# Two-layer graph network: VectorE's operands moved into a PSUM bank, and one buffer of edge weights instead of two

### Which function is being tuned?

```python
h = relu(layernorm(x))                                   # layer 0
s, v = h[:, :32] @ lin1_s, einsum('nui,uw->nwi', h[:, 32:], lin1_v)   # scaled
w0, w1, w2, w3 = split(silu(edge_attr_8 @ fc1) @ fc2)    # 32 columns each, scaled
se, ve, es, ev = s[src], v[src], edge_attr_4[:, :1], edge_attr_4[:, 1:4]
mid = [w0*se*es, w3*(ve . ev)/sqrt(3), (w1*se) x ev, (w2*es) x ve]
x = x + segment_sum(mid, dst) @ lin2                     # scaled
h = relu(layernorm(x))                                   # layer 1
coef = w_comp[edge_type_32]                              # 8 per edge
msg = edge_weight1 * sum_b (h[src] @ weight[b]) * coef[:, b]
out = x + relu(segment_sum(msg, dst) + bias)
```

### What does the change do?

One PSUM bank, number 3, is kept for VectorE: the numbers 0 to 20 (`iota_w`), both one-hots, and the source row of the pair that is picked next. `source_columns` copies the source row there once per pair and makes one comparison per half instead of 12 or 13; `node_id` is widened to 128 equal columns, and node numbers from the middle up are shifted by one on both sides. The bank is paid for by one buffer of edge weights (banks 4 and 5) in layer 0, and one bank of coefficients in layer 1. So `edge_weights` waits for the products of the chunk before, and stands behind the hidden layer and the pick. A second round of `split` at the start of layer 0 is left out.

```diff
+        VECTOR_BANK = 3
+        source_words = psum[0:NB, VECTOR_BANK, 0:128]
+        sources = source_words.bitcast(FP16)
+        iota_w = psum[:, VECTOR_BANK, 128:128 + WIN]
+        onehot = psum[:, VECTOR_BANK, 160:160 + 2 * TILES * WIN].rearrange("p (s t w) -> p s t w", s=2, t=TILES)
+        W_BANK = 4
...
-        node_id = sb("node_id", [NB, BLOCKS], FP32)
+        node_id = sb("node_id", [NB, BLOCKS, 128], FP16)
...
             def source_columns(p, u, n, r):
-                sources = src_b[0:NB, bass.ds(u * 256, 256)].rearrange("p (s e) -> p s e", s=2)
                 first, end = PICK_HALVES[n]
-                for b in range(first, end):
-                    last = nc.vector.tensor_scalar(is_src[:, b, :].rearrange("p (s e) -> p s e", s=2), sources,
-                                                   node_id[:, b:b + 1], None, ALU.is_equal)
-                last.then_inc(p.is_src_done, 1)
+                if n == 0:
+                    nc.vector.tensor_copy(source_words, src_b[0:NB, bass.ds(u * 256, 256)].bitcast(FP32))                        .then_inc(p.sources_in, 1)
+                dve.wait_ge(p.sources_in, before + 1)
+                nodes = node_id[:, first:end, :].unsqueeze(2).broadcast_to([NB, end - first, 2, 128])
+                nc.vector.tensor_tensor(
+                    is_src[:, first:end, :].rearrange("p b (s e) -> p b s e", s=2),
+                    sources.rearrange("p (s e) -> p s e", s=2).unsqueeze(1).broadcast_to([NB, end - first, 2, 128]),
+                    nodes, ALU.is_equal).then_inc(p.is_src_done, 1)
...
             def edge_pass0(r):
                 if isinstance(r, int):
-                    for g in range(GROUPS):
-                        split(n0, g)
+                    dve.wait_ge(t0_rows, 2 * GROUPS)
+                    fill_vector_bank(p0)
                 edges0(0, 0, 0, 0, 0, r, free=False)
...
             def edges1(i, s, m, r, free=True):
-                cf = psum[:, 1 + 2 * s, 0:TILES * BASES].rearrange("p (t b) -> p t b", b=BASES)
+                cf = psum[:, 1, 0:TILES * BASES].rearrange("p (t b) -> p t b", b=BASES)
...
             def edge_weights(i, s, r, free):
                 pe.wait_ge(silu_done, chunks_done(i, r))
                 if free:
-                    pe.wait_ge(prod_done, chunks_done(i - 2, r))
+                    pe.wait_ge(prod_done, chunks_done(i - 1, r))
...
                 def even(m, picks=True):
                     turn_attributes(m * 2 + 1, 1, m, r)
-                    edge_weights(m * 2, 0, r, True)
                     turn_sums(m * 2 - 2, r)
                     hidden(m * 2 + 1, 1, r)
                     if picks:
                         for n in range(2):
                             pick(p0, m + 1, n, 0, PICK_AT, r, (0, 256, picks_before(p0, m + 1, r)))
+                    edge_weights(m * 2, 0, r, True)
                     sums0(m * 2 - 1, 1, r, True, m + 1 if picks else None)
                 def odd(m, q=None, loads=1, picked_pair=None):
                     turn_attributes(m * 2 + 2, 0, m + 1, r, loads)
-                    edge_weights(m * 2 + 1, 1, r, True)
                     turn_sums(m * 2 - 1, r)
...
                     hidden(m * 2 + 2, 0, r)
                     if q is not None:
                         outputs(p0, COEF, lin2, q, r)
+                    edge_weights(m * 2 + 1, 1, r, True)
                     sums0(m * 2, 0, r, True)
...
-            def coefficients(i, s, r):
+            def coefficients(i, s, r, free=True):
                 pe.wait_ge(typ1_done, chunks_done(i, r))
+                if free:
+                    pe.wait_ge(coef_done, chunks_done(i - 1, r))
                 for h in range(H):
-                    last = nc.tensor.matmul(psum[:, 1 + 2 * s, 32 * h:32 * (h + 1)],
+                    last = nc.tensor.matmul(psum[:, 1, 32 * h:32 * (h + 1)],
```

More of the change, by code:

```diff
@@ L64 @@
 PICK_SCALE = 4096.0
-MID_NODE = NODES // 2
+MID_BLOCK = BLOCKS // 2
+MID_NODE = MID_BLOCK * NB
 PICK_HALVES = ((0, 13), (13, BLOCKS))
@@ L109, in gnn_two_layers @@
         iota_i = sb("iota_i", [128, WIN], I32)
-        iota_w = sb("iota_w", [128, WIN], FP32)
         rel_i = sb("rel_i", [128, 1], I32)
@@ L140, in gnn_two_layers @@
         table_16 = sb("table_16", [NB, BLOCKS, 2, FEAT], FP16)
-        node_id = sb("node_id", [NB, BLOCKS], FP32)
+        node_id = sb("node_id", [NB, BLOCKS, 128], FP16)
         node_i = sb("node_i", [NB, BLOCKS], I32)
         src_16 = sb("src_16", [CHUNKS, 128], FP16)
+        src_c = sb("src_c", [CHUNKS, 128], FP32)
+        upper = sb("upper", [CHUNKS, 128], FP32)
         src_b = sb("src_b", [128, CHUNKS * 128], FP16)
@@ L171, in gnn_two_layers @@
         hid = sb("hid", [128, 2, TILES // 2, 128], FP32)
-        onehot = sb("onehot", [128, 2, TILES, WIN], FP32)
         prod = sb("prod", [128, 2, TILES, 256], FP32)
@@ L195, in gnn_two_layers @@
         psum = ctx.enter_context(nc.psum_tensor("psum", [128, 8, 512], FP32))
+        VECTOR_BANK = 3
[3 more added lines that the diff above has]
+        onehot = psum[:, VECTOR_BANK, 160:160 + 2 * TILES * WIN].rearrange("p (s t w) -> p s t w", s=2, t=TILES)
+        assert 160 + 2 * TILES * WIN <= 512 and WIN <= 32
+        W_BANK = 4
         w_in = sem("w_in")
@@ L265, in __init__ @@
                 self.pick_done = sem(f"pick_done{n}")
+                self.iota_in = sem(f"iota_in{n}")
+                self.sources_in = sem(f"sources_in{n}")
                 self.pickT_copied = sem(f"pickT_copied{n}")
@@ L401, in _ @@
                     store_table0(1)
-            sp.wait_ge(src16_ready, 1)
+            sp.wait_ge(src16_ready, 3)
             sp.dma_start(src_row.rearrange("(c e) -> c e", e=128), src_16[:, :]).then_inc(src16_out, 16)
@@ L496, in _ @@
             nc.gpsimd.memset(lin2[:, :, :], 0.0).then_inc(const, 1)
-            nc.gpsimd.tensor_scalar(src_16[:, :], src_f[:, HALF + K - 1:CHUNK:K], float(-MID_NODE), None,
-                                    ALU.add).then_inc(src16_ready, 1)
-            nc.gpsimd.iota(node_i[:, :], pattern=[[NB, BLOCKS]], base=-MID_NODE, channel_multiplier=1).then_inc(cast, 1)
+            picked_src = src_f[:, HALF + K - 1:CHUNK:K]
+            nc.gpsimd.tensor_scalar(upper[:, :], picked_src, float(MID_NODE), None, ALU.is_ge).then_inc(src16_ready, 1)
+            nc.gpsimd.tensor_scalar(src_c[:, :], picked_src, float(-MID_NODE), None, ALU.add).then_inc(src16_ready, 1)
+            pool.wait_ge(src16_ready, 2)
+            nc.gpsimd.tensor_tensor(src_16[:, :], src_c[:, :], upper[:, :], ALU.add).then_inc(src16_ready, 1)
+            nc.gpsimd.iota(node_i[:, 0:MID_BLOCK], pattern=[[NB, MID_BLOCK]], base=-MID_NODE,
+                           channel_multiplier=1).then_inc(cast, 1)
+            nc.gpsimd.iota(node_i[:, MID_BLOCK:BLOCKS], pattern=[[NB, BLOCKS - MID_BLOCK]], base=1,
+                           channel_multiplier=1).then_inc(cast, 1)
             pool.wait_ge(et_in, 32)
@@ L528, in gather_pass0 @@
                 gather(p0, table0, LAST, 0, TILES, r)
-            pool.wait_ge(cast, 3)
+            pool.wait_ge(cast, 4)
             pool.wait_ge(n0.stored[0], MOVED * 3)
@@ L845, in _ @@
             copy_hT(GROUPS - 2)
-            dve.wait_ge(cast, 2)
-            nc.vector.tensor_copy(node_id[:, :], node_i[:, :]).then_inc(consts_f, 1)
             dve.wait_ge(const, 8)
-            nc.vector.tensor_copy(iota_w[:, :], iota_i[:, :]).then_inc(consts_f, 1)
             nc.vector.tensor_copy(rel_id[:, :], rel_i[:, :]).then_inc(consts_f, 1)
@@ L894, in _, with fill_vector_bank @@
             nc.vector.tensor_scalar_add(narrow[0:1, :], narrow[0:1, :], 0.0).then_inc(tables, 1)
+            def fill_vector_bank(p):
+                nc.vector.tensor_copy(iota_w, iota_i[:, :]).then_inc(p.iota_in, 1)
+                dve.wait_ge(p.iota_in, 1)
             def one_hot(p, i, s, r, free):
@@ L902, in one_hot @@
                 nc.vector.tensor_tensor(onehot[:, s, :, :], rel.broadcast_to([128, TILES, WIN]),
-                                        iota_w[:, :].unsqueeze(1).broadcast_to([128, TILES, WIN]),
+                                        iota_w.unsqueeze(1).broadcast_to([128, TILES, WIN]),
                                         ALU.is_equal).then_inc(p.onehot, 1)
@@ L956, in edges0 @@
                 dve.wait_ge(p0.gathered[k], tiles_in0(k, q, r))
-                w = psum[:, 2 + 2 * s:4 + 2 * s, :].rearrange("p b (t f) -> p (b t) f", f=128)
+                w = psum[:, W_BANK:W_BANK + 2, :].rearrange("p b (t f) -> p (b t) f", f=128)
                 w = w.rearrange("p t (j u) -> p t j u", u=MUL)
@@ L977, in edge_pass0 @@
                 edges0(1, 1, 0, 1, 0, r, free=False)
+                if isinstance(r, int):
+                    dve.wait_ge(cast, 3)
+                    nc.vector.tensor_copy(node_id[:, :, :], node_i[:, :].unsqueeze(2).broadcast_to([NB, BLOCKS, 128]))\
+                        .then_inc(consts_f, 1)
+                    dve.wait_ge(consts_f, 3)
```

(10 more changed lines are left out.)

### What did one profiled run look like?

One profiled execution on the slowest core, in us unless ns is written; L12 is line 12 of the kernel. 1 busy time (PEld: TensorE's weight loads), 2 busy tenths in 40 slices (PEclk: granted clock), 3 DMA queues, 4 the chain that ended last, 5 costly groups with the idle time before them and its releaser, 6 DMA issues.

```text
span 1985.9 us, 41331 instructions
## 1 busy us (share of the span) xinstructions
PE 1685.1 (85%) x13836; PEld 1470.3 (74%) x13836; DVE 1211.0 (61%) x4011; ACT 346.1 (17%) x1210; POOL 1470.0 (74%) x1451
## 2 busy tenths in 40 slices
PE   4999999999999999996488888878888878887885
PEld 4788878888888888885377777767777767776775
DVE  5767676677676766764465555555556555565552
ACT  5122222222222222221301011010111101101011
POOL 5777777777777777777177777777777777777773
PEclk8999999999999999997688989899898998989986
DMA  6222222222222222222111111111111111111112
GB/s 195 58 58 57 56 56 55 56 56 57 56 56 56 57 57 56 58 56 57 48 49 47 48 49 48 48 48 48 50 49 47 48 48 49 48 48 48 48 50 59
DMA packets 116442, 110.98 MB, mean 56 GB/s; under 512 B 79430, under 2 KB 93082, under 8 KB 116270
## 3 DMA queue, kind: packets, MB, share of 16 engines
q0 software_dynamic: 45568, 93.41, 17.8%
q1 hardware_dynamic: 70830, 17.01, 4.1%
HBM read 105.49 MB, written 4.83 MB: 56 GB/s over the span
## 4 chain that ended last, share of the span: by engine, by line
POOL 69%; issue 23%; PE 2%; DMA 2%; DVE 1%; POOLq 1%; ACT 1%; SPq 0%; DVEq 0%; ACTq 0%
POOL got L512 69%; PE psum L1373 1%; DMA got<-table,idx_c 1%; PE psum L1203 1%; DMA table<-rows_out 0%; DMA xs<-in_x 0%; DVE stats L813 0%; ACT hn L569 0%; DVE is_src L938 0%; PE psum L1337 0%; POOLq L509 0%; DVE xs L1033 0%; DVEq L917 0%; PE psum L1247 0%; POOLq L510 0%
## 5 line engine op out<-in xcount | busy, mean ns | idle before, releaser
L512 POOL DMA_INDIRECT got<-table,idx_c x1424 | 1455.0, 1022 | 480.2 <-issue 431.9
L1203 PE MATMUL psum<-is_src,table 125*128 125x256 f16 x4800 | 560.4, 276 | 7.7 <-DVE is_src L938 7.7
L1203 PEld LDWEIGHTS psum<-is_src,table 125*128 125x128 f16 x4800 | 472.6, 100 | 73.8 <-issue 8.1
L938 DVE TENSOR_SCALAR is_src<-src_b,node_id 125x256 f16 (+1 forms) x2400 | 492.2, 294 | 0.0
L1373 PE MATMUL psum<-oc,got 128*128 128x168 f32 x1416 | 288.8, 368 | 169.5 <-DMA got<-table,idx_c 169.5
L1373 PEld LDWEIGHTS psum<-oc,got 128*128 128x128 f32 x1416 | 261.0, 234 | 182.5 <-issue 164.0
L966 DVE TENSOR_TENSOR prod<-psum,got 128x512 f32<-128x512 f32 x404 | 250.4, 681 | 175.6 <-DMA got<-table,idx_c 175.3
L1218 PE MATMUL psum<-prod,oc 128*64 128x128 f32 x1616 | 202.8, 280 | 5.7 <-DVE prod L966 5.2
L1220 PE MATMUL psum<-prod,oc 128*63 128x128 f32 x1616 | 202.8, 280 | 0.0
L1186 PE MATMUL psum<-fc_bd,hid 128*128 128x256 f32 x808 | 196.1, 387 | 0.3 <-ACT hid L669 0.3
L1218 PEld LDWEIGHTS psum<-prod,oc 128*64 128x64 f32 x1616 | 178.2, 139 | 24.1 <-issue 14.7
(11 more groups left out here) (106 smaller groups left out, 1158.5 us busy)
## 6 DMA issues: line engine op xcount, KB each, us to landing
got<-table,idx_c POOLq DMA_INDIRECT x1424
src_b<-src_row SPq DMA_DIRECT2D x1, 3232.0 KB, 12.1
ea_c<-in_edge_attr SPq DMA_DIRECT2D x100, 32.0 KB
ea_c<-in_edge_attr SPq DMA_DIRECT2D x101, 16.0 KB, 1.8
xs<-in_x SPq DMA_DIRECT2D x5, 280.0 KB
table<-rows_out SPq DMA_DIRECT2D x5, 280.0 KB
table<-hn SPq DMA_DIRECT2D x5, 280.0 KB
out<-hn SPq DMA_DIRECT2D x5, 280.0 KB
```

The lines of the kernel that those rows point to most:

```text
L512: pool.indirect_dma_start(out=got[:, k, t, :], out_offset=None, in_=table, in_offset=bass.IndirectOffsetOnAxis(ap=idx_c[:, k, t:t + 1], ax ...
L938: last = nc.vector.tensor_scalar(is_src[:, b, :].rearrange("p (s e) -> p s e", s=2), sources, node_id[:, b:b + 1], None, ALU.is_equal)
L1203: last = nc.tensor.matmul(psum[:, bank, at:at + cols], table_16[:, b, part, :], is_src[:, b, c:c + cols], start=(b == 0 and part == 0), st ...
```

### How fast was the old version?

| what | value |
|---|---|
| median of 3 runs | 1983.47 us (1975.2 to 1984.21) |
| the profiled execution's own time | 1987.75 us |
| its span | 1985.9 us |
| PE busy | 1685.1 us (85%) |
| VectorE (DVE) busy | 1211.0 us (61%) |
| GpSimd (POOL) busy | 1470.0 us (74%) |
| ScalarE (ACT) busy | 346.1 us (17%) |
| chain that ended last | POOL 69%, issue 23% |
| layer 0 | gathers from 35.0 us until about 950 us |
| layer 1 | gathers from 993 us until 1959.7 us |

### Did it help?

The kernel now needs 2.3% less time.

The changed kernel takes 1933.42 us (median of 4 runs, 1932.64 to 1934.86), against 1980.82 us for the kernel before on the same chip: a ratio of 0.9766, 95% interval 0.9739 to 0.9794. By the medians 47 us are saved. The forecast was 1910 us with a range of 1870 to 1968.

What follows compares the result with a forecast made beforehand. The prediction took GpSimd's gathers, held back by VectorE operations with two SBUF tensors, to bound the kernel. 1983 us less 72 in the second layer, with 0 for the first, gave 1910 us, range 1870 to 1968.

Steps and rivals of the forecast that it cites:

- The sum: Whole kernel: 1983 us less 72 for the second layer, 0 for the first, gives 1910 us, range 1870 to 1968.
- What bounds the kernel, and what holds the gathers back: GpSimd's gathers bound the kernel; VectorE operations with two SBUF tensors stretch them, from about 0.95 us to a 1022 ns mean.
- The size in layer 1: Second layer: 711 gathers, each 0.11 us above the floor, give back about 78 us, counted as 72.
- The source comparison: VectorE: half a comparison, 13 x 205 ns or 2.7 us, becomes one operation between about 0.9 and 3.9 us.
- The rival: Comparison takes the long bound, 3.9 us; first layer grows 85 us over 47 pairs, kernel 1995 us; slower 0.10.
- its price, 1.8 us per pair of chunks: First layer's loop of 17.9 us per pair of chunks grows by about 1.8 us if the comparison takes the long bound.
- I estimate no gain, between -18 and +20 us: First layer: 713 gathers give at most 18 us, but moved edge-weight matmuls tighten the order; no gain, -18 to +20 us.
- the new tightness: First layer: with one edge-weight buffer, products, ScalarE's copy and the next hidden matmul follow one another more tightly.
- 8% of room: First layer: TensorE's load, stated as busy 405.54 of 440 us.
- The gathers' give-back in layer 0: First layer: 335.44 us for 344 gathers is 0.975 us each, so 713 gathers give at most 18 us.

### Why was the prediction right on the whole, and wrong on layer 0?

**The sum.** The forecast was 1910 us, 72 saved, all in layer 1 and nothing in layer 0. The measured 1933 us lie 23 us above it, inside the range of 1870 to 1968. The gain in layer 1 came, and a little more; layer 0, put at no change, lost about 30 us. That the time still fell into the range is owed in part to the range's width of 98 us, since the loss of layer 0 lies outside the bounds that the forecast gave for it.

**What bounds the kernel, and what holds the gathers back: right.** The forecast read from the trace that a VectorE operation with two SBUF tensors holds up a gather that starts during it, and one with a PSUM operand doesn't. With the change the mean gather fell from 1022 to 944 ns. With the one-hots alone put back in SBUF, so that the spread (coefficients times one-hot) has two SBUF operands again, gathers of layer 1 took 1.029 us and the kernel 1997.28 us, against 1975.75 us for the kernel before, measured beside it. That is the main cause of the gain: layer 1 became 84.0 us shorter, 60 us of it through the spread alone. The gathers of the kernel before tell the rest: from 1040 to 1900 us they took 74 us above 0.945 us each, 64 of them in gathers that began during a spread, 8.5 during a small source comparison and 0.8 during the making of a one-hot. The Trainium skill, "SBUF — State Buffer", section "Who interferes with whom", says that a VectorE instruction with two SBUF inputs contends with a GpSimd instruction that reads SBUF, and calls the ports that the two engines share an exclusive lock. The trace agrees: a gather that began 0.39 us into a 1.56 us spread took 1.99 us, and takes 0.94 us when the one-hot lies in PSUM.

**The size in layer 1: a little low.** 78 us were worked out, as 711 gathers times 0.11 us, and 72 counted. The floor of a gather is 347.86 / 369 = 0.943 us and not 0.95, and the layer has 708 gathers, so 708 x 0.118 = 84 us, all of which came, for GpSimd stayed the bound there: after, it waited for nothing but its own issue. The profiles that this is read from differ by some microseconds without any change: two kernels with layer 1 as before took 957.8 (1020.10 to 1977.88) and 956.5 us (1017.40 to 1973.90) from first to last gather, where the profile of before shows 966.7. So the gain lies between 74 and 84 us; with layer 1 alone changed the kernel took 76 us less (1899.31 against 1975.75).

**The source comparison: right.** One operation in place of 12 or 13 was bounded by 0.9 us, which no row bears out, and 3.9 us; it takes 1.89 us for 13 blocks and 1.75 us for 12, and a copy of 0.28 us per pair came with it. Its 16-bit elements cost 0.14 / 256 = 0.55 ns each. The Trainium skill, "Vector Engine (DVE) Microarchitecture Reference", section 5.1, on two results a cycle for 16-bit two-source operations, led to an estimate of about 1.9 us, and the trace agrees with 1.89 us, although one source lies in PSUM. The rival, a comparison of 3.9 us that makes the kernel slower, fell with it; its price, 1.8 us per pair of chunks, came without a working, and by the same figures two halves of 3.9 and 3.6 us instead of 2.7 and 2.5 are 2.3 us more.

**Layer 0: wrong.** The step that failed is "I estimate no gain, between -18 and +20 us". Layer 0 became 30.3 us longer. The main cause is the new place of the edge-weight matmuls, behind the hidden layer (the first matmuls of the small network) and the pick (the rows fetched on TensorE): with that place alone, in a kernel otherwise as before and with both buffers kept, 328 gathers fit into 440 us of layer 0 instead of 344, and the kernel took 2002.13 us, a ratio of 1.0129 to the kernel before (1975.75 us, measured beside it). With one buffer in addition it took 2003.94 us, and layer 0 was 27.1 us longer; the other 3 us have no cause shown. So the single buffer costs little or nothing by its wait. It costs by the place that came with it; one buffer in the old place was not tried. With layer 0 left as it was and the PSUM bank used in layer 1 alone, the kernel took 1899.31 us, a ratio of 0.9603.

The forecast saw the new tightness at the wrong point. It named the next hidden matmul, which waits for ScalarE's copy of the turned (transposed) edge attributes; that wait hardly changed (24.2 us before, 21.3 us after, from 500 to 900 us). The new one is ahead of the transposes of the sums by destination, which need ScalarE's copy of the sums (`sums_w`). Timeline of the kernel before:

```profile
523.97 1.89 PE L1186 MATMUL psum<-fc_bd,hid 128*128 128x256 f32 x8
524.06 0.38 ACT L608 ACTIVATE sums_w<-psum 127x256 f32<-127x256 f32 x1 [2.15 <-PE psum L1228]
...
525.70 0.38 PE L1236 MATMUL psum<-ident,sums_w 127*128 127x127 f32 x2
```

and of the changed kernel:

```profile
512.54 0.27 PE L1201 MATMUL psum<-ident,ea_c 128*64 128x128 f32 x1
512.74 0.38 ACT L625 ACTIVATE sums_w<-psum 127x256 f32<-127x256 f32 x1 [3.88 <-PE psum L1258]
...
513.18 0.43 PE L1266 MATMUL psum<-ident,sums_w 127*128 127x127 f32 x2 [0.37 <-ACT sums_w L625]
```

Before, the 1.89 us of edge weights covered the copy, and the transposes waited for nothing. After, they follow the attributes' transpose at once and wait. From 500 to 900 us the waits of TensorE's weight loads are, after:

```profile
PEld psum L1266 <- ACT sums_w L625: 23.0, 43, 0.6
PEld psum L1207 <- ACT xT L681: 21.3, 43, 0.8
```

23.0 us in 43 times is 0.53 us a chunk, 1.07 us a pair of chunks; the pair grew by 0.87 us (18.78 less 17.91). Before, only the second of these two waits was there. That this wait is what the new place costs is read from the traces: no run kept the place and took the wait away.

Why this could lengthen the layer at all was misread too. TensorE's 405.54 us of 440 looked like 8% of room. But that stretch reaches into the last pairs of layer 0, which have no pick; its last pick begins at 875.0 us. The kernel before, with the stretch divided (TensorE's busy time and matmuls come first, behind the length):

```profile
500.00:860.00 360.00, 343.67 (x3209) 296.61 (x3208) 256.32 (x820) 79.67 (x280) 274.40 (x281) 1.00 0.23 57
...
860.00:940.00 80.00, 61.88 (x542) 53.24 (x540) 42.44 (x105) 14.87 (x53) 61.05 (x63) 0.88 0.24 57
```

TensorE was busy 95% of the time as long as every pair had a pick, and 77% behind. So it was nearly full, and a new wait of half a microsecond per chunk had little room to hide in. The gathers' give-back in layer 0 (from 0.975 to 0.941 us, an estimate of 24 us in 716 gathers) was lost: GpSimd now waits for index lists instead, which are handed out when the chunk that held the buffer is done, 61.7 us in 41 times between 100 and 980 us, where before it waited for nothing but its issue.

```profile
POOL got L529 <- issue: 190.8, 624, 0.5
POOL got L529 <- ACT idx_c L619: 61.7, 41, 2.2
```

These are the waits of GpSimd in that stretch of the changed kernel. Together: 74 to 84 us gained in layer 1, about 30 us lost in layer 0, 47 us saved by the medians.

### What carries over to other kernels?

When GpSimd's indirect DMAs set the pace, look at which VectorE operation each long one overlaps, and move one operand of the longest two-tensor operation to PSUM; do it in the stage where GpSimd is the bound, and not where another engine is nearly full. Before moving a block of matmuls in TensorE's order, see what it covers: a copy on another engine that ran under it is exposed afterwards, and a busy share over a stretch whose load changes shows room that is not there: 92% here was 95%, and 77% at the end. A buffer given up may cost next to nothing by its wait and still cost by the order that comes with it, so try the order alone.

### What did the runs show of the hardware that was not expected?

A gather that a spread holds back ends a constant 0.81 to 0.83 us after the spread, in all of the stretched gathers of layer 1 before (90) and with the one-hots back in SBUF (93), so only the operation's remaining time counts, up to 2.33 us for one gather. One that begins just ahead of the spread passes: before, the gather at 1036.64 took 0.95 us with a spread from 1036.69.

The small comparisons of the kernel before, each on one SBUF tensor and one SBUF column, held gathers back too: of 181 gathers of layer 1 that began during one, 76 were stretched, to 1.07 us at most.

A comparison of 16-bit operands with one source in PSUM took 1.89 us for 3328 elements, 0.57 ns each, where the 32-bit spread takes 1.56 us for 1344 elements, 1.16 ns.
